# Small two-tensor VectorE steps recast with a pointer operand, and side steps moved to other slots

### What is the reference?

```python
def _layernorm(x, axis=-1, eps=1e-05):
    m = jnp.mean(x, axis=axis, keepdims=True)
    v = jnp.var(x, axis=axis, keepdims=True)
    return (x - m) / jnp.sqrt(v + eps)
...
        kv = vr[:, :, :, None, :] * x2r[:, :, None, :, :]
        k_f = jnp.fft.rfft(k.astype(jnp.float32), n=fft_size)
        y = jnp.fft.irfft(jnp.fft.rfft(kv, n=fft_size) * k_f[None, :, None, None, :], n=fft_size)[..., :L]
        skip = bias.astype(jnp.float32).reshape(H, num_heads)[None, :, :, None, None]
        y = y + kv * skip
        out = jnp.einsum('bhijl,bhil->bhjl', y, x1r)
...
        logits = jnp.einsum('bsd,de->bse', x, Wr)
        w, sel = jax.lax.top_k(logits, K_TOP)
        w = jax.nn.softmax(w, axis=-1)
        gate = jnp.einsum('bsk,bske->bse', w, jax.nn.one_hot(sel, E, dtype=w.dtype))
        for e in range(E):
            out = out + gate[..., e:e + 1] * (jnp.einsum('bsd,df->bsf', x, We[e]) + be[e])
...
    x = x + jnp.tanh(g_xattn[0]) * _L0_xattn_ref(_layernorm(x, axis=-1), L0_xattn_k, fside_S2_0, ctx_2048, ctx_2048, 8)
    x = x + jnp.tanh(g_ffn[0]) * _L0_ffn_ref(_layernorm(x, axis=-1), L0_ffn_Wr, L0_ffn_We, L0_ffn_be)
```

### What does the change do?

`shift` and `shift1` (minus mean times reciprocal deviation) are computed one tile at a time by `tensor_scalar`, with the reciprocal as a per-partition pointer, instead of by one `scalar_tensor_tensor` over both tiles. The difference of the two largest logits is no longer a VectorE step: the first goes in as the bias of ScalarE's tanh, and the router weights are halved for it. The two routing parts are summed by one `tensor_reduce` instead of a copy and an addition. `squares` gives its place to `copied`. Several side steps get other slots on ScalarE, VectorE and GpSimd.

```diff
-ADD_TOEP, ADD_TOEP_REST, ADD_KV, ADD_KV_REST = 17, 22, 3, 1
+ADD_TOEP, ADD_TOEP_REST, ADD_KV, ADD_KV_REST = 17, 22, 4, 1
...
-AT_STATS, AT_ROOT, AT_SCALES, AT_NORM = ((-10, 0), (-10, 0)), (-10, 0), (-9, 1), (-8, 0)
-AT_V, AT_BIASED, AT_SKIP, AT_SKIP_SUM = (-6, 3), (-3, 4), (3, 8), (2, 10)
+AT_STATS, AT_ROOT, AT_SCALES, AT_NORM = ((-12, 0), (-10, 0)), (-10, 0), (-9, 1), (-8, 0)
+AT_V, AT_BIASED, AT_SKIP, AT_SKIP_SUM = (-6, 3), (-3, 3), (4, 11), (2, 9)
 AT_MIX, AT_RESIDUAL, AT_ROOT1, AT_SCALES1, AT_NORM1 = (12,), ((12,), (12,)), (13,), (13,), (14,)
-AT_XN, AT_ROUND, AT_REST = (16,), (17,), (16,)
-AT_ROUTE, AT_TOP, AT_LOGISTIC, AT_ROUND_GATES, AT_GATES_T, AT_BIAS = (19,), (19,), (19,), (21,), (23,), (24,)
-POOL_GATES, POOL_GATES_REST, FIRST_GATES = (23,), (24,), 23
+AT_XN, AT_ROUND, AT_REST = (16,), (16,), (16,)
+AT_ROUTE, AT_TOP, AT_LOGISTIC, AT_ROUND_GATES, AT_GATES_T, AT_BIAS = (19,), (18,), (19,), (20,), (23,), (24,)
+POOL_GATES, POOL_GATES_REST, FIRST_GATES = (24,), (25,), 24
...
-FIRST_SKIP, FIRST_SUM, POOL_LEAD, LAST_LEAD = 2, 1, 7, 2
-ADD_BE_REST = 21
-AT_TANH, AT_GAINS, WE_ROUND, WE_REST, OTHER_REST = 1, 3, 5, (14, 16), 18
+FIRST_SKIP, FIRST_SUM, POOL_LEAD, LAST_LEAD = 2, 2, 8, 3
+ADD_BE_REST = 23
+AT_TANH, AT_GAINS, WE_ROUND, WE_REST, OTHER_REST = 1, 3, 6, (14, 17), 20
...
-                act.wait_ge(shift_s, scale_count(g, t))
+                n = NT * g + t
+                act.wait_ge(shift_s, n + 1)
...
-                act.wait_ge(diff_s, g + 1)
-                act.activation(tdiff[:], diff[:], ACT.Tanh, scale=0.5).then_inc(tdiff_s, 1)
-                act.wait_ge(tdiff_s, g + 1)
+                after(act, wts_s, TOP * g)
+                for t in range(NT):
+                    act.wait_ge(top_s, NT * g + t + 1)
+                    act.activation(tdiff[:, t:t + 1], top8[:, t, 1:2], ACT.Tanh, bias=top8[:, t, 0:1], scale=-1.0).then_inc(tdiff_s, 1)
+                act.wait_ge(tdiff_s, NT * (g + 1))
...
-                    act.activation(wr_parts[:, :, 0], wr_f[:], ACT.Copy).then_inc(wr_hi_s, 1)
+                    act.activation(wr_half[:], wr_f[:], ACT.Copy, scale=0.5).then_inc(wr_half_s, 1)
+                    act.wait_ge(wr_half_s, 1)
+                    act.activation(wr_parts[:, :, 0], wr_half[:], ACT.Copy).then_inc(wr_hi_s, 1)
...
-                dve.scalar_tensor_tensor(out=shift[:, o], in0=mv[:, o, 0], scalar=-1.0, in1=rstd[:, o],
-                                         op0=ALU.mult, op1=ALU.mult).then_inc(shift_s, 1)
+                for c in range(o.start, o.stop):
+                    dve.tensor_scalar(shift[:, c:c + 1], mv[:, c, 0:1], rstd[:, c:c + 1], -1.0, ALU.mult, ALU.mult).then_inc(shift_s, 1)
...
-                dve.scalar_tensor_tensor(out=shift1[:], in0=mv1[:, :, 0], scalar=-1.0, in1=rstd1[:],
-                                         op0=ALU.mult, op1=ALU.mult).then_inc(shift1_s, 1)
+                for t in range(NT):
+                    dve.tensor_scalar(shift1[:, t:t + 1], mv1[:, t, 0:1], rstd1[:, t:t + 1], -1.0, ALU.mult, ALU.mult).then_inc(shift1_s, 1)
...
-                parts = R[:, 0:NT * 2 * E].rearrange("p (b k e) -> p b k e", b=NT, k=2)
-                dve.tensor_copy(logits_hi[:], parts[:, :, 0]).then_inc(lhi_s, 1)
-                dve.wait_ge(lhi_s, g + 1)
-                dve.tensor_tensor(logits[:], parts[:, :, 1], logits_hi[:], ALU.add).then_inc(lcopy_s, 1)
+                parts = R[:, 0:NT * 2 * E].rearrange("p (b k e) -> p b e k", b=NT, k=2)
+                dve.tensor_reduce(logits[:], parts, op=ALU.add, axis=mybir.AxisListType.X).then_inc(lcopy_s, 1)
...
-                after(dve, tdiff_s, g)
-                dve.tensor_tensor(diff[:], top8[:, :, 0], top8[:, :, 1], ALU.subtract).then_inc(diff_s, 1)
```

More of the change, by code:

```diff
@@ L188, in build @@
         wr_f = sb("wr_f", [P, LB, E])
+        wr_half = sb("wr_half", [P, LB, E])
         wr_parts = sb("wr_parts", [P, LB, 2, E], F32R)
@@ L204, in build @@
         copied = sb("copied", [P, L])
-        squares = sb("squares", [P, L])
         mv = sb("mv", [P, TILES, 2])
@@ L229, in build @@
         xnT_lo = sb("xnT_lo", [P, 2, NT, LB, P], F32R)
-        logits_hi = sb("logits_hi", [P, NT, E])
         logits = sb("logits", [P, NT, E])
@@ L233, in build @@
         idx8 = sb("idx8", [P, NT, 8], U32)
-        diff = sb("diff", [P, NT])
         tdiff = sb("tdiff", [P, NT])
@@ L263, in build @@
         we_hi_s, we_lo_s = sem("we_hi_ready"), [sem(f"we_lo_ready{k}") for k in range(2)]
-        wr_hi_s, wr_lo_s = sem("wr_hi_ready"), sem("wr_lo_ready")
+        wr_half_s, wr_hi_s, wr_lo_s = sem("wr_halved"), sem("wr_hi_ready"), sem("wr_lo_ready")
         stats_s, mv_s, sd_s = sem("stats_ready"), sem("mean_var_ready"), sem("sd_ready")
@@ L279, in build @@
         xhi_s, xlo_s = sem("xnT_hi_ready"), sem("xnT_lo_ready")
-        logit_s, lhi_s, lcopy_s, top_s, idx_s = sem("logit_parts_ready"), sem("logits_hi_ready"), sem("logits_ready"), sem("top_ready"), sem("index_ready")
-        diff_s, tdiff_s, wts_s = sem("diff_ready"), sem("tdiff_ready"), sem("weights_ready")
+        logit_s, lcopy_s, top_s, idx_s = sem("logit_parts_ready"), sem("logits_ready"), sem("top_ready"), sem("index_ready")
+        tdiff_s, wts_s = sem("tdiff_ready"), sem("weights_ready")
         hit_s, gk_s, gate_s = sem("hit_ready"), sem("gate_of_k_ready"), sem("gate_ready")
@@ L515, in _ @@
                     pool.wait_ge(wr_hi_s, 1)
-                    pool.tensor_tensor(wr_parts[:, :, 1], wr_f[:], wr_parts[:, :, 0], ALU.subtract).then_inc(wr_lo_s, 1)
+                    pool.tensor_tensor(wr_parts[:, :, 1], wr_half[:], wr_parts[:, :, 0], ALU.subtract).then_inc(wr_lo_s, 1)
                 if slot == ADD_BE_REST:
@@ L531, in row_stats_act @@
                 row = x_sb[:, n]
-                after(act, mean_s, n - NT)
+                after(act, square_s, n - NT)
                 act.activation(copied[:], row, ACT.Copy, scale=1.0 / L, accum_out=mv[:, n, 0:1]).then_inc(mean_s, 1)
                 act.wait_ge(mean_s, n - NT + 1)
-                after(act, square_s, n - NT)
-                act.activation(squares[:], row, ACT.Square, bias=mv[:, n, 0:1], scale=-1.0, accum_out=mv[:, n, 1:2]).then_inc(square_s, 1)
+                act.activation(copied[:], row, ACT.Square, bias=mv[:, n, 0:1], scale=-1.0, accum_out=mv[:, n, 1:2]).then_inc(square_s, 1)
             def root_group(g):
@@ L548, in normalise @@
             def normalise(g, t):
-                act.wait_ge(shift_s, scale_count(g, t))
+                n = NT * g + t
+                act.wait_ge(shift_s, n + 1)
                 if g > 0:
                     act.wait_ge(turn_s, turn_count(V, g - 1, NT - 1))
-                n = NT * g + t
                 act.activation(v_sb[:, t], x_sb[:, n], ACT.Identity, bias=shift[:, n:n + 1], scale=rstd[:, n:n + 1]).then_inc(v_s, 1)
@@ L569, in normalise1 @@
             def normalise1(g):
-                act.wait_ge(shift1_s, g + 1)
                 if g > 0:
@@ L573, in normalise1 @@
                 for t in range(NT):
+                    act.wait_ge(shift1_s, NT * g + t + 1)
                     act.activation(xn[:, t], x1[:, g % 2, t], ACT.Identity, bias=shift1[:, t:t + 1], scale=rstd1[:, t:t + 1]).then_inc(xn_s, 1)
@@ L934, in top_two @@
                 dve.wait_ge(logit_s, g + 1)
-                parts = R[:, 0:NT * 2 * E].rearrange("p (b k e) -> p b k e", b=NT, k=2)
-                dve.tensor_copy(logits_hi[:], parts[:, :, 0]).then_inc(lhi_s, 1)
-                dve.wait_ge(lhi_s, g + 1)
-                dve.tensor_tensor(logits[:], parts[:, :, 1], logits_hi[:], ALU.add).then_inc(lcopy_s, 1)
+                parts = R[:, 0:NT * 2 * E].rearrange("p (b k e) -> p b e k", b=NT, k=2)
+                dve.tensor_reduce(logits[:], parts, op=ALU.add, axis=mybir.AxisListType.X).then_inc(lcopy_s, 1)
                 dve.wait_ge(lcopy_s, g + 1)
+                after(dve, tdiff_s, NT * g)
                 for t in range(NT):
```

### What did one profiled run look like?

The page is one execution under the profiler, slowest core; times in us unless marked ns, Lnnn a source line. Parts: engine busy times, 40 slices in busy tenths (PEclk is TensorE's granted clock), DMA queues, the critical chain, the costliest instruction groups (busy, mean ns, idle before and its releaser), DMA issues.

```text
span 211.1 us, 3180 instructions
## 1 busy us (share of the span) xinstructions
PE 201.8 (96%) x870; PEld 146.8 (70%) x870; DVE 167.2 (79%) x345; ACT 123.0 (58%) x288; POOL 166.4 (79%) x213
## 2 busy tenths in 40 slices
PE   6999499899999999999999999999999999999993
PEld 6755256576678776877678776877678777878872
DVE  3579789999997698779896898779897799655344
ACT  3666895749654676446935677346424644785520
POOL 2799769898699499987999699986999584367573
PEclk9999969999999999999999999999999999999999
DMA  5899959800000000000000000000000000000001
GB/s 158 240 375 378 386 139 186 154 0 2 0 3 25 0 0 28 3 25 0 10 15 9 20 0 25 3 25 2 2 25 0 28 0 25 25 2 30 25 25 50
DMA packets 8513, 12.91 MB, mean 61 GB/s; under 512 B 1280, under 2 KB 5808, under 8 KB 8496
## 3 DMA queue, kind: packets, MB, share of 16 engines
q1 hardware_dynamic: 7952, 10.61, 14.8%
q0 software_dynamic: 544, 2.10, 5.6%
HBM read 8.51 MB, written 2.10 MB: 50 GB/s over the span
## 4 chain that ended last, share of the span: by engine, by line
PE 81%; DMA 4%; SPq 4%; DVE 3%; ACT 3%; issue 3%; DVEq 0%; ACTq 0%
PE Y L749 16%; PE M L770 12%; PE M L772 11%; PE M L771 11%; PE Y L750 8%; DMA x_sb<-in_x 4%; PE T L714 4%; PE Y L744 3%; PE R L798 3%; PE Y L770 3%; PE Y L772 3%; PE Y L771 3%; PE Y L746 2%; PE R L811 2%; SPq L353 1%
## 5 line engine op out<-in xcount | busy, mean ns | idle before, releaser
L331 POOL TENSOR_TENSOR kv<-vT,cT 128x512 f32<-128x512 f32 x63 | 68.6, 1109 | 4.8 <-DVE vT L989 4.8
L749 PE MATMUL Y<-kv,toep 128*128 128x512 f32 x108 | 56.4, 603 | 0.3 <-DVE z_sb L889 0.2
L889 DVE TENSOR_TENSOR z_sb<-Y,cT 128x512 f32<-128x512 f32 x64 | 43.3, 684 | 15.4 <-PE Y L750 11.4
L482 POOL TENSOR_TENSOR we_f<-we_f,ge 128x256 f32<-128x256 f32 x60 | 44.3, 738 | 8.3 <-ACT we_f L612 3.0
L770 PE MATMUL M<-we_hi,xnT_hi 128*128 128x512 f32 x104 | 45.9, 441 | 0.0
L772 PE MATMUL M<-we_hi,xnT_lo 128*128 128x512 f32 x104 | 41.0, 394 | 0.0
L771 PE MATMUL M<-we_lo,xnT_hi 128*128 128x512 f32 x104 | 40.9, 393 | 0.0
L899 DVE TENSOR_REDUCE mixT<-z_sb 128x256 f32<-128x2304 f32 x16 | 40.7, 2543 | 0.0
L750 PEld LDWEIGHTS Y<-kv,toep 128*128 128x128 f32 x108 | 20.8, 193 | 26.5 <-issue 26.5
L625 ACT ACTIVATE ge<-M,gate 128x256 f32<-128x256 f32 x52 | 21.7, 468 | 25.2 <-issue 14.7
L750 PE MATMUL Y<-kv,toep 128*128 128x256 f32 x108 | 32.7, 385 | 0.0
(11 more groups left out here) (112 smaller groups left out, 351.8 us busy)
## 6 DMA issues: line engine op xcount, KB each, us to landing
cT<-in_ctxt SPq DMA_DIRECT2D x8, 256.0 KB, 7.0
we_f<-in_we SPq DMA_DIRECT2D x4, 512.0 KB, 9.0
we_lo<-we_f POOLq DMA_DIRECT2D x2, 1024.0 KB, 9.9
out<-we_f SPq DMA_DIRECT2D x16, 128.0 KB, 1.7
toep<-in_toep SPq DMA_DIRECT2D x3, 512.0 KB, 8.2
x_sb<-in_x SPq DMA_DIRECT2D x3, 512.0 KB, 7.9
toep<-in_toep SPq DMA_DIRECT2D x2, 256.0 KB, 4.9
x_sb<-in_x SPq DMA_DIRECT2D x2, 128.0 KB, 2.2
```

Source lines behind the costliest of these rows:

```text
L331: return eng.tensor_tensor(kv[:, (HG * g + h) % KVS], vi, cj, ALU.mult)
L482: pool.tensor_tensor(acc2[:, a], acc2[:, a], ge[:, n % GES], ALU.add).then_inc(sum_s, 1)
L749: pe.matmul(y, toep[:, n % H, 0:P], m, start=True, stop=False)
L889: dve.tensor_tensor(z_sb[:, tile % 2, q, :, :, 0:J], Y[n % Y_BANKS][:].rearrange("p n (j i) -> p n j i", i=J), ci.broadcast_to([P, NB, J, ...
```

### How long did it take before?

| what | value |
|---|---|
| median of 3 runs | 213.52 us (213.41 to 213.76) |
| profiled execution, its own time | 212.88 us |
| its span in the trace | 211.1 us |
| busy: TensorE / VectorE / ScalarE / GpSimd | 201.8 / 167.2 / 123.0 / 166.4 us |
| granted TensorE clock, mean of the span | 0.992 |
| granted clock in the slice from 26.4 to 31.7 us | 6 tenths of full speed (9 in all others) |
| GpSimd busy in the two slices from 10.6 to 21.1 us | 9 tenths or more |
| chain that ended last | TensorE 81%, DMA 4%, VectorE 3%, ScalarE 3%, issue 3% |

### Faster or slower?

Run time went up by 0.9%.

The changed kernel took 215.09 us (median of 16 runs, 213.19 to 218.39), the kernel before in the same rounds 212.75 us (16 runs, 211.79 to 213.76). The ratio is 1.009, with a 95% interval from 1.0069 to 1.0111: slower by 0.9%, where 211.2 us and a gain had been forecast. The ratio leaves out executions more than 1.5% above the fastest of their kernel, four of the changed kernel's 16, the profiled one (217.37 us, span 215.6 us) among them. Its clock fell once more than before's; the same kernel was therefore profiled again among the experiments, in an execution without any fall of the clock (213.62 us, span 211.8 us).

What follows compares the result with a forecast made beforehand. TensorE, never idle from about 40 to 207 us, bounds the kernel; only the time before 40 us can shrink, by 1.5 us (slow clock stays) to 2.8 us (it goes), giving 211.2 us, range 210.0 to 213.2.

Steps and rivals of the forecast that it cites:

- the pointer form escapes the wait: Third group's shift, 2.57 us behind GpSimd products, was to take about 0.15 us a step and be ready near 23.0 us.
- the first transposes come 0.75 us earlier: Before 40 us: with VectorE 2.3 us earlier, v_sb starts near 24.6 instead of 25.3 us and TensorE resumes 0.75 us earlier.
- the fill: The run before about 40 us, the only place where it could shorten; claimed gain between 1.5 and 2.8 us.
- the slow clock: TensorE's half clock before 40 us, for one convolution; gain 1.5 us if it stays, 2.8 us if it goes.
- TensorE's second wait: Before 40 us, TensorE waits again, for z_sb, because VectorE is 2.3 us late; claimed to go.
- the slow stretch: One convolution at half clock after TensorE waits for z_sb; perhaps goes, worth 1.3 us.
- the steady stretch: About 40 to 207 us: TensorE never idle, 20.00 us of work in 20.00 us; shorter VectorE steps buy nothing.
- The way to slower that was named: Seven steady groups: routing asked one slot early, gates a slot later, TensorE waits about 0.4 us each; 215.5 us; slower: 0.11.

### Why was the prediction wrong?

**The main cause.** A VectorE step that the change left as it was, `hit` (which expert numbers equal the top-two indices, 32 elements per partition), reads two SBUF tensors. In the changed kernel it falls, in the first group, into GpSimd instructions that follow one another without a gap, and takes 3.38 and 3.81 us in two profiles instead of 0.18 us. VectorE is then late with the first expert unit, and TensorE, which had not stood still there, waits 1.93 and 2.12 us. With nothing altered but one of `hit`'s two inputs, moved to PSUM, it takes 0.19 us beside the same GpSimd work, TensorE's wait is gone, and the kernel goes from 1.0117 times before (1.0047 to 1.0188) to 0.9959 times (0.9932 to 0.9987). In one of the two profiles the clock fell behind the wait as well (granted 0.50 from 57 to 59 us). Mean clocks of 0.984 or less were seen in 7 of the changed kernel's 16 executions, in none of the 10 with the input in PSUM and in 1 of 25 of the kernel before. The Trainium skill, page "SBUF — State Buffer", section "Who interferes with whom", states that a VectorE instruction with two SBUF inputs contends with a GpSimd instruction that reads SBUF; this pair of runs agrees. The Trainium skill, same page, section "Summary: rules for kernel authors", has the second one blocked until the first finishes; here the block lasted, in the profile with 3.38 us, over four GpSimd instructions, the longest of them 1.27 us, and the measurement decides.

**That the pointer form escapes the wait: right, on a thin basis.** The forecast took a one-element step at about 0.15 us and had `shift` ready near 23.0 us. The row it went by was a step whose second operand is a constant, not a pointer, so that this part was a guess that held. Two pointer steps took 0.34 us, beginning at 23.01 us, beside three GpSimd products.

**That the first transposes come 0.75 us earlier: right, but for x.** From the start of ScalarE's statistics, which wait for x to land, to these transposes it was 7.77 us in the kernel before (18.69 to 26.46) and 7.04 us in each of the five profiles with the pointer form: 0.73 us less. But x landed later each time. In the two profiles of the changed kernel the statistics began 0.17 and 0.57 us later, so that the transposes came 0.56 us (25.90) and 0.16 us (26.30) earlier. Whether the change makes x land later is not shown.

**That the fill (the first 39 us, up to the transposes of `xn`) gains 1.5 us with the slow clock and 2.8 us without: too much, and the clock mostly fell.** The lower figure is more than its parts: 0.75 us for the first transposes and 0.23 us for TensorE's second wait, which did go, make 0.98 us, and no row was named for the rest. Measured at the transposes of `xn`, the fill was 2.11 us shorter in an execution whose clock never fell, 0.54 us shorter with one fall (with `hit` in PSUM), and 0.41 us longer in the execution profiled first, where the clock was at half from 25.9 us until about 31.8 us. If what x cost by landing late (0.57 and 0.44 us) is added back, the first two are 2.68 and 0.98 us. By this estimate the gain with the slow clock is 0.98 us instead of 1.5 us, and the slow stretch itself was worth 1.70 us instead of 1.3 us.

The slow stretch did not hang on the second wait. In the kernel before the granted clock was already down (0.51 from 27.80 to 28.85 us) when that wait began, behind TensorE's wait of 2.75 us ahead of the transposes. That first wait stayed, at 2.96 to 3.99 us in the five profiles, and the clock fell behind it in four of them. So whether the slow stretch goes differed from execution to execution: mean clocks of 0.998 or more were seen in 3 of 16 executions of the changed kernel, 5 of 10 with `hit` in PSUM, 3 of 10 with the slots of before, and 1 of 25 of the kernel before. With `hit` in PSUM these have spans of 209.4 to 210.0 us; the other five, at 0.990 to 0.992, have 210.5 to 211.3 us, no shorter than the kernel before at that clock (210.1 to 212.5 us).

**That the steady stretch is untouched: the step that failed.** The prediction said that TensorE is never idle from about 40 to 207 us, that the change leaves its order alone, and that "what can shorten the run lies in the fill before 40 us". That says what cannot shorten the run, not what can lengthen it: the stretch between the first and the second transposes of `xn` grew by 2.84 us at full clock (21.09 against 18.25), most of it through the wait of `hit`. The prediction had itself read that the old `shift` began inside GpSimd's products and ended as they ended. The same can befall every VectorE step with two SBUF inputs, and the moved slots should have been checked for those that remain. In the kernel before, `hit` was short in the first group while GpSimd was idle for 1.10 us, waiting for the weights, and the change filled that pause. In all groups it followed there on `diff`, a step of the same form that the change removes and that took the waits in its place: 0.40 us in the first group and up to 1.20 us in later ones, where TensorE did not wait for it. With all slots put back and the recast kept, the kernel took 0.9944 times before's time (0.9900 to 0.9989).

**The way to slower that was named: wrong in place.** It was to be about 0.4 us of TensorE's time in each of seven steady groups, since VectorE asks for the routing early and GpSimd makes the gates late. VectorE did wait for the routing 17.3 us in all, and that cost nothing: from the second group's transposes of `xn` to the end both kernels take 153.8 us. The loss was one wait in the first group, at full clock 2.84 us between the two transposes of `xn`, of which TensorE's wait is 2.12 us. That the 215.5 us named for this way lies near the 215.09 us measured is a coincidence; seven times 0.4 us on the 213.52 us of the kernel before would have made 216.3 us. With `hit` in PSUM 0.43 us of the stretch's growth remain (18.68 against 18.25). TensorE's timelines show some 0.25 us of it ahead of the routing matmuls and 0.20 us where TensorE needs the bank of the first expert unit again; VectorE had stood still for 1.05 us ahead of that unit until GpSimd's gates came, so the late gates did cost something, once.

### What carries over to other kernels?

A tiny VectorE step with two SBUF inputs can cost what GpSimd happens to be doing, so when side steps move, go through all such steps and ask what GpSimd runs beside each one; a pause of GpSimd that looks like waste may be what keeps one short. Where such a step feeds the bottleneck engine, give it one input as a pointer or in PSUM rather than choosing its slot. An engine that is never idle tells that nothing beside it can bring a gain there; it does not tell that nothing can bring a loss.

### What did the runs show of the hardware?

- The wait need not end with the GpSimd instruction that runs when VectorE's step begins. In the kernel before it did for `diff` (92.36 to 93.56 us, behind one `kv_lo` of 92.27 to 93.55 us), but `hit` passed over three starts of new GpSimd instructions in the first profile of the changed kernel (46.79 to 50.17 us) and over four in the second (44.29 to 48.10 us, begun inside the `kv` product ahead of the four that are shown). Both times it ended as the next `kv` ended, with no idle time of GpSimd to be seen there. Why at that one is open.
- The pointer form has a price where nothing is in the way: 0.33 to 0.34 us for two steps against 0.16 to 0.18 us for the former single step over both tiles where it was shortest.
- In the changed kernel the time of an execution goes with its mean granted clock. Of its 16 runs, three at 1.000 have spans of 211.4 to 211.9 us, six at 0.992 of 212.3 to 213.4 us, four at 0.984 of 213.9 to 215.2 us and three at 0.976 of 215.6 to 216.6 us. In the kernel before, the one execution of 25 at 1.000 was not shorter (211.3 us) than those at 0.990 to 0.992 (210.1 to 212.5 us). After an idle time of TensorE of 3.09 us the clock stayed at 2.4 GHz in one profile, and after 2.96 us it was at 1.2 GHz in another, so that the size of the idle time alone did not decide it.
